# Reordering the start of the experts, one set of loads and the late query work of a two-layer transformer block

**Profiler page.** The page is one execution under the profiler, slowest core; times in us unless marked ns, Lnnn a source line. Parts: engine busy times, 40 slices in busy tenths (PEclk is TensorE's granted clock), DMA queues, the critical chain, the costliest instruction groups (busy, mean ns, idle before and its releaser), DMA issues.

```text
span 1179.8 us, 34255 instructions
## 1 busy us (share of the span) xinstructions
PE 1050.6 (89%) x14122; PEld 802.9 (68%) x14122; DVE 847.6 (72%) x1771; ACT 794.0 (67%) x1181; POOL 641.7 (54%) x579
## 2 busy tenths in 40 slices
PE   3799999999999997769999998998999999997854
PEld 1377777777777775348987776766777777776423
DVE  4678888888888854574146787887888888844677
ACT  3567778788877765434554577776888887776545
POOL 6567777777777600224374475766677777610000
PEclk8789999999999998678999999999999999998857
DMA  5534456544455350011535254435544555400000
GB/s 168 144 106 118 118 139 164 142 130 127 125 142 146 96 141 2 1 55 36 156 115 138 56 142 113 122 86 156 138 130 123 142 138 134 106 15 1 2 1 19
DMA packets 144750, 121.91 MB, mean 103 GB/s; under 512 B 46809, under 2 KB 127954, under 8 KB 144594
## 3 DMA queue, kind: packets, MB, share of 16 engines
q1 hardware_dynamic: 143154, 118.79, 37.5%
q10 hardware_dynamic: 1440, 0.92, 0.3%
HBM read 37.29 MB, written 0.52 MB: 32 GB/s over the span
## 4 chain that ended last, share of the span: by engine, by line
PE 63%; DVE 21%; ACT 5%; issue 4%; SPq 3%; DMA 2%; POOL 1%; ACTq 0%; DVEq 0%; POOLq 0%
PE ps L462 14%; PE ps L477 12%; PE ps L489 12%; DVE row_max L814 7%; PE ps L442 6%; PE ps L436 5%; PE ps L1335 4%; SPq L326 3%; PE ps L1322 2%; DVE max_parts L824 2%; ACT probs L718 1%; DVE q_cur L831 1%; PE ps L504 1%; PE ps L425 1%; DVE max_parts L822 1%
## 5 line engine op out<-in xcount | busy, mean ns | idle before, releaser
L814 DVE TENSOR_REDUCE row_max<-ps 128x1 f32<-128x401 f32 (+1 forms) x1024 | 556.8, 571 | 150.2 <-PE ps L462 134.2
L718 ACT ACTIVATE probs<-ps 128x1024 f32<-128x1024 f32 (+1 forms) x416 | 418.0, 1025 | 102.2 <-PE ps L477 92.8
L462 PE MATMUL ps<-arena,q_max 96*128 96x401 bf16 (+1 forms) x1024 | 324.8, 344 | 29.5 <-DVE row_max L814 15.0
L477 PE MATMUL ps<-q_cur,arena 112*128 112x128 bf16 (+1 forms) x3328 | 255.6, 220 | 7.5 <-ACT probs L718 5.1
L477 PEld LDWEIGHTS ps<-q_cur,arena 112*128 112x128 bf16 (+1 forms) x3328 | 218.8, 99 | 42.4 <-ACT probs L718 8.1
L489 PE MATMUL ps<-probs,v_sb 128*18 128x128 f32 x6656 | 213.4, 274 | 0.0
L489 PEld LDWEIGHTS ps<-probs,v_sb 128*18 128x18 f32 x6656 | 168.8, 98 | 37.1 <-issue 28.3
L927 POOL TENSOR_TENSOR k_rest<-k_rest,k_parts 128x512 f32<-128x512 f32 (+1 forms) x128 | 133.2, 1041 | 107.4 <-ACT k_rest L702 107.3
L732 POOL TENSOR_TENSOR ctx_r<-ctxT,ctx_r 128x512 fp32r<-128x512 f32 x84 | 107.8, 1285 | 148.7 <-ACT ctx_r L726 148.7
L462 PEld LDWEIGHTS ps<-arena,q_max 96*128 96x128 bf16 x1024 | 96.7, 100 | 125.9 <-issue 60.9
L442 PE MATMUL ps<-w_v,ctxT 128*128 128x128 f32 (+1 forms) x832 | 131.7, 280 | 0.9 <-ACT k_rest L702 0.9
(11 more groups left out here) (254 smaller groups left out, 1062.6 us busy)
## 6 DMA issues: line engine op xcount, KB each, us to landing
arena<-k_parts SPq DMA_DIRECT2D x576, 128.0 KB, 2.6
ctxT<-in_ctx SPq DMA_DIRECT2D x96, 256.0 KB, 2.8
v_sb<-in_w SPq DMA_DIRECT2D x24, 256.0 KB, 2.9
arena<-k_parts SPq DMA_DIRECT2D x192, 16.2 KB, 1.9
q_compact<-q_parts SPq DMA_DIRECT2D x18, 128.0 KB, 2.5
o_raw<-in_w SPq DMA_DIRECT2D x8, 256.0 KB, 2.6
ctxT<-in_ctx SPq DMA_DIRECT2D x32, 32.5 KB, 2.7
q_compact<-q_parts ACTq DMA_DIRECT2D x6, 128.0 KB, 2.5
```

Source lines behind the costliest of these rows:

```text
L462: nc.tensor.matmul(ps[:, max_bank(b, u, banks), 0:n], q_max[b.par][:, p, :, :], k_stack[b.par][0:QROWS, p, c0:c0 + n], start=True, stop=Tr ...
L477: last = nc.tensor.matmul(SC[buf_of(b, t)][0:KT[t], p // 4, 128 * (p % 4):128 * (p % 4) + 128], k_stack[b.par][:, p, 128 * t:128 * t + KT[ ...
L718: nc.scalar.activation(probs[0:KT[t], pbuf(b, t), :].rearrange("k (a c) -> k a c", a=2), SC[buf_of(b, t)][0:KT[t], :, :], ACT.Exp).then_in ...
L814: nc.vector.tensor_reduce(row_max[:, j, p:p + 1], ps[:, max_bank(b, u, banks), 0:MAX_PART[j][1]], axis=AX.X, op=ALU.max).then_inc(s_red, 1)
```

**Starting point.**

| | before |
|---|---|
| median of 3 runs | 1179.16 us (1178.46 to 1180.44) |
| profiled execution, its own time | 1181.6 us |
| its span | 1179.8 us |
| TensorE busy | 1050.6 us (89%) |
| VectorE busy | 847.6 us (72%) |
| ScalarE busy | 794.0 us (67%) |
| GpSimd busy | 641.7 us (54%) |
| mean granted TensorE clock | 0.935 |
| key parts on ScalarE, mean of one: `L700`, `L702` | 598, 597 ns |
| key parts on GpSimd, mean of one: `L927`, `L929`, `L932` | 1041, 867, 922 ns |

**Task.**

```python
x = x + _L0_xattn_ref(ctx, ctx, _layernorm(x), ...)      # 16 heads, softmax over 1601 keys
x = x + _L0_attn_ref(_layernorm(x), ...)                 # causal linear attention
x = x + _L0_ffn_ref(_layernorm(x), ...)                  # 8 experts, top 2, below
x = x + _L1_xattn_ref(_layernorm(x), ctx, ctx, mask, ...)
x = x + _L1_attn_ref(_layernorm(x), ...)
x = x + _L1_ffn_ref(_layernorm(x), ...)

def _L0_ffn_ref(x, Wg, bg, W1, b1, W2, b2):
    gate_probs = softmax(x @ Wg + bg)
    selected = gate_probs * one_hot(top_k(gate_probs, 2)).sum(-2)
    selected = selected / (selected.sum(-1, keepdims=True) + 1e-08)
    h = gelu(einsum('bsf,efh->bseh', x, W1) + b1)
    expert_out = einsum('bseh,ehf->bsef', h, W2) + b2
    return einsum('bsef,bse->bsf', expert_out, selected)
```

**Change tried.**

- Experts: the loads of the first two `w_1` wait for the end of layer 0 instead of the end of the linear attention, and GpSimd splits them, behind its work for the linear attention. VectorE takes the low part of the tokens' first half as soon as the norm's first half is there; TensorE runs the first product of step 0 on these 512 tokens, and only then the norm's second half, the gates and the two key chunks. ScalarE copies those key chunks out behind the gelu of step 0. A load of the exponential's table is placed ahead of the gates. The sums for the quantised weights go to the end of layer 0.
- Layer 0: ScalarE issues the four context loads of batch 2, each behind a copy of values, instead of SyncE behind 48 stack DMAs. ScalarE takes the two high parts of that batch between the first exponentials.
- Layer 1: the norm of tokens 512 to 1023 (`L390`) is spread over four places of batch 2; their compaction (`L333`) moves from batches 4 and 5 to batch 5 alone. The latter holds in layer 0 too.

In the diff the renaming of `sp_ctx` to `load_ctx` (with the engine as an argument) and the PSUM bank of the weight sums are left out.

```diff
@@ -347,20 +347,18 @@
                         compact(sp, 0)
                 for j in range(NCH):
                     sp_stack(sp, b0 + 1, j)
-                for j in range(NCH):
-                    sp_ctx(sp, b0 + 2, j)
 
             def pair(b2, first, last):
                 for b in (b2, b2 + 1):
                     for j in range(NCH):
                         if (b + 3).exists():
-                            sp_ctx(sp, b + 3, j)
+                            load_ctx(sp, b + 3, j)
                         if (b + 2).exists():
                             sp_stack(sp, b + 2, j, reader=b)
-                        if b2.i == 2:
-                            if b.off == 0 and j == 0:
+                        if b.number == 5:
+                            if j == 0:
                                 sp.wait_ge(s_qs, 2 * L + 2)
-                            compact(sp, 1, range(SLOTS)[4 * b.off + j:4 * b.off + j + 1])
+                            compact(sp, 1, ((0,), (1, 2), (3, 4), (5,))[j])
 
             batches(L, pair)
             if L == 0:
...
@@ -383,10 +381,14 @@
                 last = nc.vector.bn_aggr(mv[:, t, 0, :], st6[:, t, 0, :])
             last.then_inc(s_var, 1)
 
-        def dve_normed(v, n, g):
+        def dve_rstd(v, n, g):
             v.wait_ge(s_std, 2 * n + g + 1)
             v_link(v, nc.vector.reciprocal(rstd[:, 4 * g:4 * g + 4], std[:, 4 * g:4 * g + 4]))
-            for t in range(4 * g, 4 * g + 4):
+
+        def dve_normed(v, n, g, tiles=None):
+            if tiles is None:
+                dve_rstd(v, n, g)
+            for t in tiles or range(4 * g, 4 * g + 4):
                 nc.vector.tensor_scalar(xn_of(n, t), x_tok[:, t, :], mv[:, t, 0, 0:1], rstd[:, t:t + 1],
                                         ALU.subtract, ALU.mult).then_inc(s_xn, 1)
 
...
@@ -772,14 +774,17 @@
                     act_ones(ac, part)
                 for j in range(NCH):
                     act_V(ac, b0, j, PVB + j % 2)
-
-            for j in range(2):
-                act_high(ac, b0 + 2, j)
+                    load_ctx(ac, b0 + 2, j)
+            else:
+                for j in range(2):
+                    act_high(ac, b0 + 2, j)
 
             def pair(b2, first, last):
                 for b in (b2, b2 + 1):
                     for t in range(NKT):
                         act_exp(ac, b, t)
+                        if L == 0 and b.number == 0 and t < 2:
+                            act_high(ac, b + 2, t)
                         if L and b.number == 1 and t == 12:
                             act_std(ac, LN_OF["x1"], 1)
                         if L and b.number == 4 and t == 0:
...
@@ -896,8 +901,10 @@
                                 dve_bias(v, LN_OF[f"x{L}"], b_o[L])
                         if L and b.number == 1 and k == 12:
                             dve_stats(v, 1)
-                        if L and b.number == 2 and k == 12:
-                            dve_normed(v, LN_OF["x1"], 1)
+                        if L and b.number == 2 and k == 5:
+                            dve_rstd(v, LN_OF["x1"], 1)
+                        if L and b.number == 2 and k in (8, 12, 16, 19):
+                            dve_normed(v, LN_OF["x1"], 1, [4 + (8, 12, 16, 19).index(k)])
                         if b.number == (4 if L else 1) and k in (8, 13, 18, 23):
                             dve_qparts(v, L, 1, (8, 13, 18, 23).index(k))
                         for n, u in units_at(b, k):
...
@@ -911,6 +918,7 @@
             if L == 0:
                 v.wait_ge(d_rest, 16 * len(REST))
                 v_link(v, nc.vector.tensor_scalar(keep[:, :], keep[:, :], 0.0, None, ALU.is_equal))
+                dve_weight_abs(v)
             dve_stats(v, 0)
             dve_norm(v, end - 2)
             dve_normed(v, AFTER[L], 0)
...
@@ -1137,7 +1145,6 @@
                     transposed(t - 1)
             act_std(ac, MOE, 0)
             transposed(TILES - 1)
-            act_std(ac, MOE, 1)
 
         def pool_lin(po):
             po.wait_ge(s_x, B // 2)
...
@@ -1150,10 +1157,22 @@
                                         kerT[:, 0, 128 * t:128 * t + 128].rearrange("c (i o n) -> c i o n", i=2, o=1).broadcast_to(shape),
                                         head_mask.rearrange("c (o h p) -> c o h p", o=1, p=1).broadcast_to(shape),
                                         ALU.mult).then_inc(l_blk, 1)
+            for n in range(2):
+                po.wait_ge(d_w1[n], 16)
+                nc.gpsimd.tensor_tensor(w_1r[n][:, 0, :], w_1[n], zero_col[:, 0:1].broadcast_to([128, HID]), ALU.add).then_inc(m_wh, 1)
+                po.wait_ge(m_wh, n + 1)
+                nc.gpsimd.tensor_tensor(w_1r[n][:, 1, :], w_1[n], w_1r[n][:, 0, :], ALU.subtract).then_inc(m_w, 1)
+
+        def dve_x_low(v, g):
+
+            half = slice(512 * g, 512 * g + 512)
+            v.wait_ge(m_xh, g + 1)
+            nc.vector.tensor_tensor(x_r[:, 1, half], xnT[:, half], x_r[:, 0, half], ALU.subtract).then_inc(m_x, 1)
 
         def dve_lin(v):
             dve_bias(v, LIN, b_o[2])
             nc.vector.memset(v_lin[:, :, :, HD::HD + 1], 1.0)
+            dve_weight_mean(v)
 
             def stats(g):
 
...
@@ -1226,7 +1245,9 @@
             add(TILES - 1)
             v.wait_ge(l_x, TILES)
             dve_stats(v, 1)
+            dve_x_low(v, 0)
             dve_normed(v, MOE, 1)
+            dve_x_low(v, 1)
             v.sem_inc(g_arena, 1)
 
 
...
@@ -1256,8 +1277,8 @@
 
             def first_layer(s):
                 e, n = s % E_, s % 2
-                if s < 2:
-                    sp.wait_ge(g_arena, 1)
+                if s == 0:
+                    sp.wait_ge(s_PV, nth(13, Bt(0, B // 2, -1), NKT - 1))
                 wait(sp, m_w, s - 1)
                 sp.dma_start(w_1[n], at(flat1, e * (D * HID), D * HID).rearrange("(c h) -> c h", h=HID)).then_inc(d_w1[n], 16)
 
...
@@ -1266,6 +1287,8 @@
                 e, n = s % E_, s % 2
                 if s + 1 < STEPS:
                     first_layer(s + 1)
+                if s == 0:
+                    sp.wait_ge(g_arena, 1)
                 wait(sp, m_dn, s - 1)
                 sp.dma_start(w_2[n], at(flat2, e * (D * HID), D * HID).rearrange("(h c f) -> h c f", h=128, c=HC)).then_inc(d_exp[n], 16)
                 if 4 <= s < 4 + NCH:
...
@@ -1301,12 +1324,14 @@
                 nc.vector.tensor_scalar(dst, w, -1.0, None, ALU.max).then_inc(f_w, 1)
 
         def pe_moe(pe):
-            for t in range(TILES):
-                pe.wait_ge(s_xnT, 2 * MOE + t // 4 + 1)
-                last = nc.tensor.matmul(ps[:, 0, E_ * t:E_ * t + E_], xnT[:, 128 * t:128 * t + 128], w_g[:, :],
-                                        start=True, stop=True)
-            last.then_inc(g_lg, 1)
-            pe_weight_sum(pe)
+            def second_half_and_gates():
+                pe_ln(pe, MOE, 1, bank=2)
+                for t in range(TILES):
+                    pe.wait_ge(s_xnT, 2 * MOE + t // 4 + 1)
+                    last = nc.tensor.matmul(ps[:, 0, E_ * t:E_ * t + E_], xnT[:, 128 * t:128 * t + 128], w_g[:, :],
+                                            start=True, stop=True)
+                last.then_inc(g_lg, 1)
+                pe_keys_ahead(pe, Bt(1, 0, 0), range(2))
 
             b0 = Bt(1, 0, 0)
 
...
@@ -1362,6 +1387,8 @@
 
             for s in range(STEPS):
                 up(s)
+                if s == 0:
+                    second_half_and_gates()
                 if s == 1:
                     pe.wait_ge(g_sel, 1)
                     for t in range(TILES):
...
@@ -1385,8 +1412,12 @@
 
         def act_moe(ac):
             for g in range(2):
+                act_xnT(ac, MOE, g, bank=(MX, 2)[g])
                 ac.wait_ge(s_xnT, 2 * MOE + g + 1)
                 nc.scalar.activation(x_r[:, 0, 512 * g:512 * g + 512], xnT[:, 512 * g:512 * g + 512], ACT.Copy).then_inc(m_xh, 1)
+                if g == 0:
+                    act_std(ac, MOE, 1)
+                    nc.scalar.activation(shift2[:, 0, 1:2], zero_col[:, 0:1], ACT.Exp)
             ac.wait_ge(g_sub, 1)
             nc.scalar.activation(g_exp, g_logit, ACT.Exp).then_inc(g_ex, 1)
 
...
@@ -1413,6 +1444,8 @@
                     if c == 0:
                         wait(ac, m_dn, s - 1)
                     nc.scalar.activation(hT[n][:, c, :], ps[:, UP + c, :], ACT.Gelu_apprx_tanh, bias=b_1[:, s % E_, c:c + 1]).then_inc(m_h, 1)
+                if s == 0:
+                    act_keys_ahead(ac, b0, range(2))
                 if s == 1:
                     ac.wait_ge(g_selTp, 1)
                     nc.scalar.activation(selT.rearrange("e (a n) -> e a n", a=2), ps[0:E_, 0:2, :], ACT.Copy).then_inc(g_selT, 1)
...
@@ -1457,29 +1490,14 @@
                 if s == 15:
                     pool_qmax(po, b0 + 1)
 
-        def dve_first_split(v):
-
-            for n in range(2):
-                v.wait_ge(d_w1[n], 16)
-                nc.vector.tensor_copy(w_1r[n][:, 0, :], w_1[n]).then_inc(m_wh, 1)
```

(35 more changed lines are left out.)

**Forecast.** TensorE, busy for 89% of the span, was taken to set the pace, so only its idle places could win: -3.2 - 3 - 1 + 2.6 + 0.4 = -4.2 us, giving 1175.0 us, between 1168.5 and 1182.

**Outcome.** The edit cost 0.73% of the run time.

| | before | after |
|---|---|---|
| median of 10 runs each, in turns | 1178.81 us | 1187.68 us |
| ratio after to before, 95% interval | | 1.0073 (1.0053 to 1.0094) |
| profiled execution, its own time | 1181.6 us | 1188.46 us |
| its span | 1179.8 us | 1186.6 us |
| mean granted TensorE clock | 0.935 | 0.932 |

The kernel became slower by 0.73%, some 8.9 us by the medians. Between the two profiles the span grew by 6.8 us (their executions lie 6.9 us apart); TensorE's busy time took 2.9 us of that and its idle time the rest, while the other engines' busy times moved by 3 us or less.

What follows compares the result with a forecast made beforehand.

Steps and rivals of the forecast that it cites:

- The removed stand: Layer 1, batch 4: TensorE's 3.19 us stand, while SyncE waits for late query parts, goes with the compaction in batch 5: 3 us gained.
- First batch of layer 0: TensorE waits 4.54 us for batch 2's split context; loading from ScalarE's queue, some 5 us earlier, gains 3.2 us.
- The norm in four pieces: Layer 1: the norm in one piece holds VectorE for 3.66 us; spread, it costs TensorE about 1 us less.
- Experts: Start of the experts: first product earlier, but late key chunks delay GpSimd and step 2's first product; 2.6 us lost.
- delays the bias product by about 1.6 us: Experts: four key copies on ScalarE, 2.4 us, ahead of the second gelu and transposed gates, delay the bias product about 1.6 us.
- End of layer 0 and the weight sums: End of layer 0: the weight sums placed there cost 0.4 us.
- The slower time that it named: GpSimd's key copies, ones and weight split lose some 9 us, attention gains half lost: 1185 us; slower by over 0.2%: 0.17.

**Why the prediction was wrong.**

The prediction was 1175.0 us, a gain of 4.2 us; measured were 1187.68 us, a loss of 8.9 us. Below, a mark is the start of VectorE's copy of a batch's row maxima, one for each batch and layer, and a stage is the time between two marks in the profiles. "The variants" are the changed kernel with one thing altered: with the compaction (SyncE's six copies of the late query parts) put back into batches 4 and 5, with its six parts in the first two places of batch 5, or with GpSimd's wait for it moved. A fourth kernel is the one before with the compaction in batch 5 as its one change.

- **The main cause, which the sum left out.** "With the compaction in batch 5 this goes: 3 us": the move of the late query parts was costed by the stand of TensorE that it removes, and not by who reads the parts. GpSimd, in the order of its program, waits for all six before it begins batch 6. Before, the last one was there 4.85 us ahead of that wait; the change issues it 13.75 us later against its surroundings, so GpSimd stood for 8.94 us in layer 0 and 8.90 us in layer 1, and the split of batch 8's keys and context, which follows in its order, came late to TensorE (a stand of 4.64 us in layer 0 and 4.56 us in layer 1). The stages from the mark of batch 6 to that of batch 7 grew by 7.4 and 6.7 us, 14.1 us in all. The runs show it from each side, beside 1177.44 us for the kernel before: with the compaction alone put back the kernel took 1175.28 us; the compaction alone, on the kernel before, gave 1187.13 us; the six parts in the first two places of batch 5 gave 1169.66 us; and with only GpSimd's wait moved behind two key splits, and SyncE untouched, 1176.19 us. The Trainium skill, "TensorE: Matmul & The Clock Gate", section "Architectural detail: the array is 16× 32×32, not 1× 128×128", says "GPSIMD is per-Q7 strict FIFO": each of GpSimd's processors (Q7) takes its instructions in the order in which they were queued. The traces agree: with the wait moved it split the next keys at 215.30 us, and with the wait ahead of them at 223.96.
- **The removed stand: right in kind, mis-sized.** The prediction gave 3 us for the stand of TensorE in batch 4 of layer 1. The stage from the mark of batch 3 to that of batch 6 shrank by 4.9 us in each kernel with the compaction in batch 5, and by only 0.25 us in the changed kernel with the compaction put back. The sum priced the stand (3.19 us) by its length alone; before, the granted clock was 0.67 in the 5 us behind it (part at 1.2, part at 2.4 GHz), and with the stand TensorE's busy time in this stage fell by 1.5 us too.
- **First batch of layer 0: about right.** It said 3.2 us gained by context loads from ScalarE's queue. From the mark of batch 0 to that of batch 6 the changed kernel and the three variants, which keep these loads, are 3.9 to 4.1 us shorter, and the fourth kernel, without them, is 0.5 us longer. In the changed kernel the first load was issued 9 us earlier (43.34 instead of 52.33 us) and not 5, but ScalarE's table load and first exponential stood ahead of the split, as argued, and it began 3.7 us earlier.
- **The norm in four pieces: right in kind, mis-sized.** It said 1 us; the stage from the mark of batch 2 to that of batch 3 of layer 1 is 4.4 us shorter in all four profiles that have it, and unchanged in the one kernel without it. The piece of 3.66 us held VectorE; before, TensorE then stood for 2.66 us behind the row maxima and ran at a granted clock of 0.57 (mostly 1.2 GHz) from 731 to 734 us; after, this stand is gone and the clock is 1.00 (2.4 GHz) throughout. TensorE's idle time in the stage fell by 2.7 us and its busy time by 1.7 us.
- **Experts: right in direction, too large, and one step was wrong.** It said 2.6 us lost. From the last add of the linear attention to the first product of step 2 the changed kernel takes 31.6 us instead of 30.0, the three variants 31.2 to 31.4: 1.2 to 1.5 us lost. As argued, the two chunks of layer 1's keys come late to GpSimd, behind them the fill (23.5 instead of 19.1 us from the add) and the split that TensorE waits for. But the step "delays the bias product by about 1.6 us" failed: the copy of the transposed gates, which the bias product needs, starts 19.7 us after the add instead of 20.2, since the exponential came 2.0 us earlier against the add and not 0.4.
- **End of layer 0 and the weight sums.** It said 0.4 us lost. From VectorE's preparation of the mask (`keep`) to the last add the profile of after is 2.9 us longer than that of before, the three variants, with the same code here, -0.8 to +0.7 us. Most of the excess goes with the granted clock of the stretch: 65.9 us at 0.75 in the changed kernel, 63.0 us at 0.77 before, and in the variants 63.8 and 63.2 us at 0.79 and 62.2 us at 0.82. The code as it was before took 62.5 us at 0.79 (the fourth kernel), so 0.7 to 1.3 us of it can be a cost of the new code.
- **The slower time that it named** was 1185 us, by a chain on GpSimd at the start of the experts that loses some 9 us. The measured time lies near it by chance: that chain lost 1.2 to 1.5 us, and the loss came from the compaction.

With the six parts early enough for GpSimd, the same change gained 7.8 us (1169.66 against 1177.44 us), more than the 4.2 us forecast.

**What to carry to other kernels.**

When a transfer moves to a later place in its queue, find every engine that waits for it and read the slack in the trace: the time at which the waiter comes to its wait less the landing of the last transfer. A move longer than that slack turns into a wait; here the slack was 4.85 us, the move 13.75 us and the wait 8.9 us. The waiter can stand in a function that the change does not touch, and a wait ahead of a batch stops everything behind it on an engine that keeps its order, also work that needs none of the data. Price a stand of TensorE with the clock behind it and not by its length alone: here one of 3.19 us was worth 4.9 us.

**What the runs showed of the hardware.**

A stand of TensorE cost more than its length. In the changed kernel it stood for 4.64 us in layer 0, the stage lost 7.4 us, and the granted clock was 0.50 (1.2 GHz) in the first 4 us behind the stand; with the six parts of the compaction early, the same stage ran at a granted clock of 1.00 (2.4 GHz) throughout. The two stands of layer 1 that the change removed were worth 4.9 us at a length of 3.19 us and 4.4 us at 2.66 us. A shorter stand went either way: with GpSimd's wait moved, TensorE stood for 1.74 us in each layer; in layer 0 the clock behind it stayed at 1.00 and the stage lost 1.5 us, in layer 1 the clock was 0.80 (a mix of the two levels) in the 8.3 us behind it and the stage lost 3.1 us.

The clock also fell where no long stand shows: the longest just ahead of the fall was 0.60 us. In the kernel with GpSimd's wait moved, 14 us between the marks of batches 14 and 15 of layer 1 ran at 0.76, with TensorE busy for 12.86 of 14 us in it; this is its line in the view by windows:

```profile
1020.00:1034.00 14.00, 12.86 (x144) 9.45 (x142) 10.12 (x18) 7.44 (x10) 2.78 (x4) 0.76 0.27 65
```

The same stretch of the kernel with the six parts in two places, with TensorE busy for 12.53 us:

```profile
1015.00:1029.00 14.00, 12.53 (x174) 9.03 (x173) 12.73 (x22) 9.32 (x13) 2.79 (x4) 1.00 0.27 66
```

TensorE was about as busy in both; why the clock was lowered in the first and not in the second stays open. Such stretches may be a part of the spread between executions of one kernel (1173.4 to 1187.2 us for the kernel before); that is not shown, as each kernel has one profile. A difference of a few us in one stage of two profiles is thus weak evidence, and a stage is better compared over several.
